# Attention scores from two half-height row tiles instead of one zero-padded stack, with a new instruction order

## The chip, the cores and the metric

The kernel runs on one Trainium2 chip, on its 8 cores; each core computes 8 of the 64 batch entries by itself, and nothing is exchanged between cores. The metric is the device time of the slowest core in microseconds. The texts use short names: PE is the matrix engine TensorE (PEld its weight loads), DVE VectorE, ACT ScalarE, POOL GpSimd, SP SyncE, which here only issues transfers.

## What is computed

One layer: cross attention over 256 positions with 8 heads of 8 channels, then a feed-forward block whose activations and weights are rounded to small blocks of 32 with a shared exponent. Cut to what matters here:

```python
def xattn(x, c):                      # per batch entry: 64 channels, 256 positions
    q, k, v = Wq @ x + bq, Wk @ c + bk, Wv @ c + bv
    q, k = rope(heads(q)), rope(heads(k))        # 8 heads, [256, 8] each
    scores = q @ k.T / sqrt(8)                   # [256, 256] per head
    return Wo @ (softmax(scores) @ heads(v)) + bo
x = x + xattn(layernorm(x), ctx)
x = x + ffn(layernorm(x))   # quantised x, gate and up, silu(gate) * up, quantised, down
```

## The kernel before

**Pairs, batches, tiles, units.** A core works on 4 pairs of batch entries (p). A pair fills 128 partitions with 2 x 64 channels. Each batch entry has 8 heads, taken as 4 tiles of 2 heads; a head of a batch is a unit, so there are 64 units (n), 8 to a batch.

**Exact scores in bfloat16.** q and k are cut into three bfloat16 parts (high, middle, low: first_rotation on DVE for pair 0, high_part and middle_part on ACT and cut_rest and cut_low on POOL for the others), and 6 products of parts make one score: 6 x 8 = 48 rows of contraction per head. q_stack holds, for each tile and each of its heads, 96 rows of which the other head's 48 are zero (set once by memset at line 1063); k_stack holds both heads' 96 rows. scores (line 546) makes a unit's [256, 256] scores as two matmuls over 96 rows, 256 columns each. head_max (854) takes their negated row maxima on DVE. When 8 units are done, cut_max cuts the maxima into three bfloat16 parts (4 small DVE steps), turn_max (607) transposes them on PE, evacuate_max (736) copies them, and load_max_rows (482) writes them by transfer as rows 96 to 98 of q_stack, beside rows of ones in k_stack (503). scores_t (560) then makes the transposed scores with the maximum already taken off, as one matmul over 99 rows and 512 columns (both heads) for each half of the keys. exp (718) on ACT writes the probabilities, pv (572) multiplies them with v and a column of ones, four heads side by side in 32 columns each.

**How the stacks are filled.** For pair 0, load_first_tiles (433, 435) moves rows from parts straight into the stacks, three issues a tile; SP issues tiles 0 and 2 of a batch, ACT tiles 1 and 3. For pairs 1 to 3, parts_out (460) writes the parts to a scratch in memory and load_stack (473, 475) reads them back, three issues a batch.

**Buffers.** Scores have two banks of PSUM (one for each head of a tile), so scores(n) waits for head_max(n - 2); transposed scores have two as well, so scores_t(n) waits for exp(n - 2). Projections, transposes, gate and up share three banks (M0, M1, M2).

**Order.** Every engine runs its instructions strictly in the order of one list of steps, AT, written out by hand: for each kind of work the step of each of its items. Within a step the kinds come in a fixed order. A waiting instruction holds up all that stands behind it on its engine. Weights of the feed-forward block are quantised in six chunks between the attention's work (w_amax 1034, w_power 1039, w_inverse 1044, w_add 398, w_round 1053 to 1060 on DVE; w_scaled 1188, w_subtract 1197, w_quant 1202 on POOL) and transposed on PE.

The two matmuls around which the change is made:

```python
nc.tensor.matmul(ps[:, S_BANK + hh, qt * T:(qt + 1) * T],              # scores, for qt in 0, 1
                 q_stack[0:STACK_ROWS, slot, hh, tile, qt * P:(qt + 1) * P],
                 k_stack[0:STACK_ROWS, slot, tile, :], start=True, stop=True)
nc.tensor.matmul(ps[:, T_BANK + kt, :], k_stack[0:SHIFT_ROWS, slot, tile, kt * P:(kt + 1) * P],
                 q_stack[0:SHIFT_ROWS, slot, :, tile, :], start=True, stop=True)   # scores_t
```

## Time and profile before

| | us |
|---|---|
| median of 3 runs (142.88 to 144.31) | 144.14 |
| the profiled execution's own time | 144.3 |
| its span on the slowest core (core 0) | 142.4 |
| spans of the 8 cores | 136.5 to 142.4 |
| DVE busy | 117.6 |
| PE busy | 103.3 |
| POOL busy | 80.5 |
| ACT busy | 76.4 |

The span runs from the first to the last instruction of core 0; the 1.9 us beside it lie around the program. Busy time of PE counts each matmul to the modelled end of its record, so neighbouring records overlap. Transfers are issued by SP and ACT; their issue takes time on that engine's queue, their landing comes later.

### The profile page before, as it was taken

The numbers are of one execution on the slowest core, as the hardware profiler recorded it, in microseconds if no ns is written. First come the engines' busy times: TensorE is split into PE (matmuls) and PEld (weight loads), VectorE is DVE, ScalarE is ACT, GpSimd is POOL, SyncE is SP. The second block draws the span as 40 slices with busy tenths as digits, with TensorE's granted clock in tenths as the row PEclk, the third lists the DMA queues.
The fourth block names the chain that finished last, engine by engine and source line by source line (L and its number), as shares of the span: only waits on it lengthen the run. The fifth ranks groups of instructions, "written<-read, shape, count | busy, mean of one in ns | idle before, by whom it ended". The sixth has DMA issues, their size and how long they took to land.

```text
span 142.4 us, 2260 instructions; the slowest of 8 cores (136.5 to 142.4 us)
## 1 busy us (share of the span) xinstructions
PE 103.3 (73%) x700; PEld 52.7 (37%) x704; DVE 117.6 (83%) x271; ACT 76.4 (54%) x148; POOL 80.5 (57%) x73
## 2 busy tenths in 40 slices
PE   0091721962899774998899999999899966647652
PEld 0180601831355221343544475543444442313330
DVE  5636997994387999999999999999969695999921
ACT  4005440453347765468777878896879835323130
POOL 7602179469973679276919868339168726246000
PEclk9999555598556999779999999999999999985555
DMA  5899944427543083330733120000000001010011
GB/s 90 200 296 239 357 188 62 78 37 150 119 134 96 2 163 70 100 115 6 157 76 102 39 86 0 0 6 5 3 0 2 5 0 37 0 37 0 2 37 37
DMA packets 12787, 11.15 MB, mean 78 GB/s; under 512 B 1371, under 2 KB 11099, under 8 KB 12775
## 3 DMA queue, kind: packets, MB, share of 16 engines
q1 hardware_dynamic: 11879, 10.62, 29.0%
q10 hardware_dynamic: 896, 0.39, 1.7%
q8 instruction: 5, 0.08, 0.2%
q14 instruction: 7, 0.06, 0.1%
HBM read 7.21 MB, written 2.88 MB: 71 GB/s over the span
## 4 chain that ended last, share of the span: by engine, by line
PE 33%; DVE 30%; ACT 9%; issue 9%; DMA 6%; POOL 5%; ACTq 4%; SPq 1%; POOLq 0%; DVEq 0%
DVE nm L854 11%; PE ps L560 6%; PE ps L546 6%; DMA tables_sb<-in_tables 6%; PE ps L572 5%; PE ps L588 5%; ACTq L433 3%; DVE w_raw L398 3%; ACT probs L718 2%; PE ps L648 2%; PE ps L631 2%; DVE hg L963 1%; POOL qk_rest L1178 1%; PE ps L666 1%; ACT tanh_sb L795 1%
## 5 line engine op out<-in xcount | busy, mean ns | idle before, releaser
L854 DVE TENSOR_REDUCE nm<-ps 128x2 f32<-128x512 f32 x64 | 41.4, 681 | 5.8 <-PE ps L546 5.5
L718 ACT ACTIVATE probs<-ps 128x512 f32<-128x512 f32 x64 | 35.7, 596 | 10.3 <-PE ps L560 9.5
L546 PE MATMUL ps<-k_stack,q_stack 96*128 96x256 bf16 x128 | 26.3, 300 | 10.6 <-DMA k_stack<-parts_sb 5.6
L560 PE MATMUL ps<-q_stack,k_stack 99*128 99x512 bf16 x64 | 23.3, 407 | 0.9 <-DMA q_stack<-nm_t 0.5
L546 PEld LDWEIGHTS ps<-k_stack,q_stack 96*128 96x128 bf16 x128 | 10.3, 104 | 26.5 <-DVE nm L854 10.8
L572 PE MATMUL ps<-probs,v_sb 128*32 128x256 f32 x256 | 19.2, 403 | 0.2 <-ACT o_sb L724 0.2
L1197 POOL TENSOR_TENSOR w_r<-w_raw,w_quanta 128x1024 bf16<-128x1024 f32 x6 | 12.8, 2128 | 5.7 <-DVE w_raw L398 5.7
L1202 POOL TENSOR_TENSOR w_q<-w_r,w_pow 128x1024 bf16<-128x1024 bf16 x6 | 12.2, 2037 | 4.0 <-DVE w_r L1060 4.0
L588 PE MATMUL ps<-xn,w_attn_sb 128*128 128x256 f32 x16 | 8.3, 622 | 6.5 <-POOL xn L1143 6.5
L404 POOL TENSOR_TENSOR y<-inter,inv 128x512 f32<-128x512 f32 x6 | 6.4, 1065 | 11.2 <-DVE inv L986 11.2
L1188 POOL TENSOR_TENSOR w_raw<-w_raw,w_inv 128x1024 f32<-128x1024 f32 x6 | 11.5, 1909 | 0.3 <-DVE w_inv L1044 0.3
L781 ACT CAST parts_sb<-qk 128x768 bf16<-128x768 f32 (+1 forms) x8 | 5.8, 778 | 8.6 <-issue 5.4
L1034 DVE TENSOR_REDUCE w_am<-w_raw 128x32 f32<-128x1024 f32 x6 | 7.2, 1213 | 3.4 <-DMA w_raw<-in_w_gate 3.3
L560 PEld LDWEIGHTS ps<-q_stack,k_stack 99*128 99x128 bf16 x64 | 6.1, 100 | 9.6 <-ACT probs L718 4.2
L572 PEld LDWEIGHTS ps<-probs,v_sb 128*32 128x32 f32 x256 | 6.3, 111 | 8.0 <-issue 5.0
L597 PE MATMUL ps<-w_attn_sb,c_in 128*128 128x128 f32 x16 | 3.5, 360 | 6.8 <-DMA c_in<-in_ctx 6.8
L764 ACT ACTIVATE qk_raw<-ps,tables_sb 128x256 f32<-128x256 f32 x8 | 3.3, 468 | 9.1 <-DMA tables_sb<-in_tables 8.7
L754 ACT COPY iq_t<-ps 128x512 bf16<-128x512 bf16 x8 | 4.7, 588 | 6.1 <-PE ps L657 6.0
L398 DVE TENSOR_TENSOR w_raw<-w_raw,w_quanta 128x1024 f32<-128x1024 f32 x6 | 7.9, 1323 | 0.0
L588 PE MATMUL ps<-c_in,w_attn_sb 128*128 128x256 f32 x16 | 7.9, 592 | 0.0
L1183 POOL TENSOR_TENSOR parts_sb<-qk_rest,parts_sb 128x512 bf16<-128x512 f32 x3 | 3.9, 1313 | 6.1 <-ACT parts_sb L788 6.1
L1138 POOL TENSOR_TENSOR rstd<-var,minus_half 128x1 f32<-128x1 f32 x4 | 3.0, 758 | 7.5 <-DVE var L849 7.5
(96 smaller groups left out, 204.2 us busy)
## 6 DMA issues: line engine op xcount, KB each, us to landing
parts_scratch<-parts_sb SPq DMA_DIRECT2D x12, 192.0 KB, 3.5
q_stack<-parts_scratch SPq DMA_DIRECT2D x12, 96.0 KB
k_stack<-parts_scratch SPq DMA_DIRECT2D x6, 192.0 KB
w_raw<-in_w_gate SPq DMA_DIRECT2D x2, 512.0 KB, 8.1
w_raw<-in_w_up SPq DMA_DIRECT2D x2, 512.0 KB, 10.6
w_raw<-in_w_down SPq DMA_DIRECT2D x2, 512.0 KB, 7.0
x_in<-in_x SPq DMA_DIRECT2D x4, 128.0 KB, 7.6
c_in<-in_ctx SPq DMA_DIRECT2D x4, 128.0 KB, 7.0
```

Source lines behind the costliest of these rows:

```text
L398: ops.tensor_tensor(y, y, w_quanta[:, c % 2, :], ALU.add).then_inc(done, 1)
L404: ops.tensor_tensor(blocks(y2[:, n, :]), blocks(inter[:, n, :]), spread(inv2[:, n, :], 16), ALU.mult).then_inc(done, 1)
L546: mm = nc.tensor.matmul(ps[:, S_BANK + hh, qt * T:(qt + 1) * T], q_stack[0:STACK_ROWS, slot, hh, tile, qt * P:(qt + 1) * P], k_stack[0:STA ...
L560: nc.tensor.matmul(ps[:, T_BANK + kt, :], k_stack[0:SHIFT_ROWS, slot, tile, kt * P:(kt + 1) * P], q_stack[0:SHIFT_ROWS, slot, :, tile, :], ...
L572: mm = nc.tensor.matmul(ps[32 * j:32 * j + 32, O_BANK, g * T:(g + 1) * T], v_sb[:, p % 2, kt, 8 * b + 4 * g + j, :], probs[:, quad % 2, j ...
L588: nc.tensor.matmul(ps[:, M0 + i // 2, (i % 2) * T:(i % 2 + 1) * T], w_qk[:, i, :], src, start=True, stop=True).then_inc(s_qkp, 1)
L718: nc.scalar.activation(probs[:, (n // 4) % 2, (n // 2) % 2, n % 2, :], ps[:, T_BANK + n % 2, :], ACT.Exp, scale=HD ** -0.5).then_inc(s_exp, 1)
L854: nc.vector.tensor_reduce(nm[:, b, NM.index("maximum"), at:at + NQ], ps[:, S_BANK + n % 2, :].rearrange("p (q k) -> p q k", q=NQ), AX.X, A ...
L1034: nc.vector.tensor_reduce(chunk(w_am, c, SCALES), blocks(chunk(w_raw, c)), AX.X, ALU.max, apply_absolute_value=True).then_inc(s_wam, 1)
L1188: nc.gpsimd.tensor_tensor(blocks(chunk(w_raw, c)), blocks(chunk(w_raw, c)), spread(chunk(w_inv, c, SCALES), SCALES), ALU.mult).then_inc(s_ ...
L1197: nc.gpsimd.tensor_tensor(w_r[:, c % 2, :], chunk(w_raw, c), w_quanta[:, c % 2, :], ALU.subtract).then_inc(s_wr, 1)
L1202: nc.gpsimd.tensor_tensor(blocks(chunk(w_q, c)), blocks(w_r[:, c % 2, :]), spread(chunk(w_pow, c, SCALES), SCALES), ALU.mult).then_inc(s_w ...
```

## The change

q and k of a head go into the same 48 rows of one tensor, stacks: head 0 of a tile at rows 0 to 47, head 1 at rows 64 to 111 (HEAD_SPAN is 64); q and k lie beside each other in the free dimension. There are no zero planes. The rows of maxima lie behind each head's own rows (48 to 50 and 112 to 114), with ones beside them in the k half, set by memset on DVE; the tile of ones and its transfer are gone.

scores stays two matmuls of 256 columns, now over 48 rows. scores_t makes one head's both halves of the keys: two matmuls of 256 columns over 51 rows, instead of one of 512 for both heads. Each transfer into the stacks carries q and k of a head: two issues a tile or a batch instead of three, in runs twice as long; parts and scratch are laid out so that each product's q and k parts are neighbours. The maxima are turned by two transposes of 24 columns instead of one of 48, copied as 24 x 256 instead of 48 x 128, and loaded by two transfers of 12 runs (one for each head of the tiles, each with its own semaphore) instead of one of 48. The list AT is new throughout; STEPS goes from 315 to 313. The diff, cut to its core:

```diff
-                for hh in range(2):
-                    eng.dma_start(q_stack[HEAD_ROWS * hh:HEAD_ROWS * (hh + 1), b, hh, tile, :],
-                                  parts[at + HD * hh:at + HD * (hh + 1), 0, 0:PRODUCTS, :]).then_inc(loaded, 16)
-                eng.dma_start(k_stack[0:STACK_ROWS, b, tile, :],
-                              parts[at:at + 2 * HD, 0, PRODUCTS:2 * PRODUCTS, :]).then_inc(loaded, 16)
+                for hh in range(2):
+                    own = parts[at + HD * hh:at + HD * (hh + 1), 0, :, :]
+                    eng.dma_start(stacks[HEAD_SPAN * hh:HEAD_SPAN * hh + HEAD_ROWS, b, tile].rearrange("r w t -> r (w t)"),
+                                  own.rearrange("d (r w) t -> d r (w t)", w=2)).then_inc(loaded, 16)
...
-            def load_max_rows(p, b):
+            def load_max_rows(p, b, hh):
+                at, own = HEAD_SPAN * hh + HEAD_ROWS, PARTS * TILES
                 sp.wait_ge(s_nme, 2 * p + b + 1)
...
+                    stacks[at:at + PARTS, (2 * p + b) % SLOTS, :, 0, :],
+                    nm_t[own * hh:own * (hh + 1), b, :]).then_inc(s_mxl[2 * p + b][hh], 16)
...
                 for qt in range(NQ):
                     mm = nc.tensor.matmul(ps[:, S_BANK + hh, qt * T:(qt + 1) * T],
-                                          q_stack[0:STACK_ROWS, slot, hh, tile, qt * P:(qt + 1) * P],
-                                          k_stack[0:STACK_ROWS, slot, tile, :], start=True, stop=True)
+                                          stacks[at:at + HEAD_ROWS, slot, tile, 0, qt * P:(qt + 1) * P],
+                                          stacks[at:at + HEAD_ROWS, slot, tile, 1, :], start=True, stop=True)
...
-                nc.tensor.matmul(ps[:, T_BANK + kt, :], k_stack[0:SHIFT_ROWS, slot, tile, kt * P:(kt + 1) * P],
-                                 q_stack[0:SHIFT_ROWS, slot, :, tile, :], start=True, stop=True).then_inc(s_st, 1)
+                for kt in range(2):
+                    mm = nc.tensor.matmul(ps[:, T_BANK + hh, kt * T:(kt + 1) * T],
+                                          stacks[at:to, slot, tile, 1, kt * P:(kt + 1) * P],
+                                          stacks[at:to, slot, tile, 0, :], start=True, stop=True)
+                mm.then_inc(s_st, 1)
...
-                nc.vector.memset(q_stack[:, 2 * i:2 * i + 2, :, :, :].bitcast(I32), 0).then_inc(s_clear, 1)
+                for at in (HEAD_SPAN // 2, HEAD_SPAN + HEAD_SPAN // 2):
+                    done = nc.vector.memset(stacks[at:at + HEAD_SPAN // 2, 2 * i:2 * i + 2, :, 1, :].bitcast(I32), ONES)
+                done.then_inc(s_ones, 1)
```

Of the list, the kinds that decide the first third (the others move too):

```diff
-    "parts_out": (35, 72, 115),
-    "stacks": (21, 27, 50, 52, 90, 98, 132, 153),
-    "load_max": (48, 71, 99, 124, 147, 168, 198, 226),
+    "parts_out": (41, 74, 117),
+    "stacks": (18, 21, 55, 56, 92, 105, 137, 161),
+    "load_max": (50, 51, 69, 70, 101, 103, 127, 131, 150, 153, 171, 174, 200, 204, 224, 226),
-    "project_qk": (4, 5, 13, 15, 30, 34, 43, 57),
-    "turn_max": (47, 68, 92, 111, 145, 165, 196, 225),
+    "project_qk": (4, 5, 18, 20, 37, 47, 69, 74),
+    "turn_max": (46, 67, 92, 118, 147, 169, 198, 221),
-    "evacuate_qk": (5, 6, 16, 19, 33, 44, 51, 75),
-    "first_tiles": (21, 34),
-    "high": (14, 27, 57, 98),
-    "middle": (20, 32, 65, 107),
+    "evacuate_qk": (5, 8, 21, 25, 48, 50, 73, 83),
+    "first_tiles": (18, 28),
+    "high": (12, 33, 63, 101),
+    "middle": (15, 36, 69, 107),
-    "w_add": (32, 79, 109, 131, 171, 198),
-    "normalise_x": (3, 12, 28, 42),
-    "low": (33, 68, 113),
-    "w_subtract": (37, 86, 120, 135, 174, 215),
-    "w_amax": (5, 13, 19, 20, 28, 58),
-    "first_rotation": (6, 11, 14, 15, 16, 17, 18),
+    "w_add": (33, 61, 74, 140, 177, 201),
+    "normalise_x": (3, 17, 33, 61),
+    "low": (38, 72, 113),
+    "w_subtract": (36, 64, 99, 142, 183, 205),
+    "w_amax": (5, 18, 19, 30, 36, 64),
+    "first_rotation": (9, 10, 12, 13, 14, 16, 17),
```

## Rows read from the trace of the kernel before

**Rows 1.** Busy time by stretch; columns: stretch, its length, each engine, PEclk, transfers.
```profile
0.00:25.90 25.90, 9.76 (x28) 7.24 (x29) 18.32 (x33) 6.91 (x16) 13.24 (x22) 0.78 0.76 200
25.90:45.30 19.40, 15.02 (x55) 8.19 (x55) 13.86 (x30) 8.84 (x18) 14.58 (x11) 0.68 0.48 108
45.30:76.50 31.20, 26.33 (x211) 11.19 (x208) 30.78 (x64) 21.43 (x42) 19.83 (x13) 0.95 0.38 89
76.50:98.60 22.10, 21.62 (x191) 11.18 (x193) 21.67 (x56) 18.01 (x36) 14.66 (x11) 1.00 0.08 23
98.60:110.80 12.20, 11.57 (x100) 5.20 (x103) 10.51 (x32) 10.54 (x22) 7.54 (x6) 1.00 0.01 3
110.80:142.40 31.60, 18.99 (x125) 9.72 (x126) 22.44 (x62) 10.70 (x19) 10.65 (x13) 0.76 0.05 17
sum 142.40, PE 103.29 PEld 52.72 DVE 117.56 ACT 76.43 POOL 80.49; mean PE 17.21 PEld 8.79 DVE 19.59 ACT 12.74 POOL 13.41
```

**Rows 2.** Chain of work that ended last: start, length, engine; first and last PE pieces.
```profile
76.52 0.39 PE ps L546 x2
...
98.58 0.45 PE ps L648 x2
```

**Rows 3.** Timeline up to the first maximum: start, length, engine, line, operation.
```profile
11.67 0.84 ACT L764 ACTIVATE qk_rot<-ps,tables_sb 128x256 f32<-128x256 f32 x2
...
13.64 0.84 SPq L453 DMA_DIRECT2D w_raw<-in_w_down  x2
...
14.15 1.22 DVE L1034 TENSOR_REDUCE w_am<-w_raw 128x32 f32<-128x1024 f32 x1
...
17.65 0.69 DVE L1030 TENSOR_TENSOR parts_sb<-qk_rest,parts_sb 128x512 bf16<-128x512 f32 x1
...
19.64 0.71 ACT L788 CAST parts_sb<-qk_rest 128x256 bf16<-128x256 f32 x2
...
20.50 1.49 SPq L433 DMA_DIRECT2D q_stack<-parts_sb  x2
...
22.03 0.64 SPq L435 DMA_DIRECT2D k_stack<-parts_sb  x1
...
24.38 1.03 PE L546 MATMUL ps<-k_stack,q_stack 96*128 96x256 bf16 x4 [5.57 <-DMA k_stack<-parts_sb]
...
25.94 1.27 DVE L854 TENSOR_REDUCE nm<-ps 128x2 f32<-128x512 f32 x2
```

**Rows 4.** Timeline around 32 to 41 us, all engines.
```profile
31.85 3.16 SPq L460 DMA_DIRECT2D parts_scratch<-parts_sb  x4
...
32.24 2.12 POOL L1197 TENSOR_TENSOR w_r<-w_raw,w_quanta 128x1024 bf16<-128x1024 f32 x1
...
34.95 1.22 PE L588 MATMUL ps<-xn,w_attn_sb 128*128 128x256 f32 x2 [2.67 <-POOL xn L1143]
...
37.83 2.75 DVE L854 TENSOR_REDUCE nm<-ps 128x2 f32<-128x512 f32 x4 [3.94 <-PE ps L546]
...
38.59 1.38 SPq L473 DMA_DIRECT2D q_stack<-parts_scratch  x2
```

**Rows 5.** Transfers by issue: KB each, median us from issue to landing.
```profile
w_raw<-in_w_down SPq DMA_DIRECT2D x2, 512.0 KB, 7.0
```

**Rows 6.** Groups of instructions: busy us, mean ns, idle time before them.
```profile
L398 DVE TENSOR_TENSOR w_raw<-w_raw,w_quanta 128x1024 f32<-128x1024 f32 x6 | 7.9, 1323 | 0.0
...
L1053 DVE TENSOR_SCALAR w_quanta<-w_raw 128x1024 int16<-128x1024 int16 x6 | 5.2, 861 | 0.9 <-POOL w_raw L1188 0.9
...
L736 ACT COPY nm_t<-ps 48x128 bf16<-48x128 bf16 x8 | 2.1, 258 | 5.3 <-PE ps L607 5.3
```

**Rows 7.** Timeline of PE from 95 to 99 us.
```profile
95.76 0.38 PE L560 MATMUL ps<-q_stack,k_stack 99*128 99x512 bf16 x1
96.06 0.64 PE L572 MATMUL ps<-probs,v_sb 128*32 128x256 f32 x8
96.64 0.39 PE L560 MATMUL ps<-q_stack,k_stack 99*128 99x512 bf16 x1
...
97.75 0.38 PE L560 MATMUL ps<-q_stack,k_stack 99*128 99x512 bf16 x1
97.97 0.38 PE L546 MATMUL ps<-k_stack,q_stack 96*128 96x256 bf16 x2
98.19 0.38 PE L560 MATMUL ps<-q_stack,k_stack 99*128 99x512 bf16 x1
```

More of the change, by code:

```diff
@@ L50 @@
 SLOTS = 4
-NM = ("maximum", "rest", "high", "middle", "low")
+NM = {"maximum": (0, 0), "rest": (0, 1), "high": (1, 0), "middle": (1, 1), "low": (1, 2)}
 BLOCK = 32
@@ L329, in xattn_ffn @@
         s_nme = sem("nm_evacuated")
-        s_mxl = [sem(f"max_rows_loaded{i}") for i in range(2 * PAIRS)]
+        s_mxl = [[sem(f"max_rows_loaded{i}_{hh}") for hh in range(2)] for i in range(2 * PAIRS)]
         s_st = sem("scores_t_ready")
@@ L605, in turn_max @@
                 take(M2, frees=(s_nme, 2 * p + b + 1))
-                upper_halves = nm[:, b, NM.index("high"):, :].rearrange("p r h -> p (r h)").bitcast(BF16)[:, 1::2]
-                nc.tensor.transpose(m2_bf[0:PARTS * NQ * HEADS, 0:P], upper_halves, ident[:, :]).then_inc(s_nmt, 1)
+                upper_halves = nm[:, b, 1].rearrange("p h r a -> p (h r a)").bitcast(BF16)[:, 1::2]
+                rows = 2 * PARTS * TILES
+                for qt in range(NQ):
+                    mm = nc.tensor.transpose(m2_bf[0:rows, qt * P:(qt + 1) * P], upper_halves[:, rows * qt:rows * (qt + 1)],
+                                             ident[:, :])
+                mm.then_inc(s_nmt, 1)
             def turn_out(p):
@@ L775, in high_part @@
                         for loaded in s_tile:
-                            act.wait_ge(loaded, 48)
+                            act.wait_ge(loaded, 32)
                     else:
                         act.wait_ge(s_scr[p - 3], 16 * TILES)
-                for w, to in ((0, Q_HIGH), (1, K_HIGH)):
-                    own = p == 0
-                    nc.scalar.copy(parts[:, p % 2, to.start + own:to.stop], repeated(qk[:, w, :], 3 - own)
-                                   ).then_inc(s_high, 1)
+                for w in range(2):
+                    to, times = (ALL_HIGH[w], 3) if p else (OTHER_HIGH[w], 2)
+                    nc.scalar.copy(parts[:, p % 2, to], repeated(qk[:, w, :], times)).then_inc(s_high, 1)
             def middle_part(p):
                 act.wait_ge(s_rest[p], 1)
-                for w, to in ((0, Q_MIDDLE), (1, K_MIDDLE)):
-                    own = p == 0
-                    nc.scalar.copy(parts[:, p % 2, to.start + own * to.step:to.stop:to.step],
-                                   repeated(qk_rest[:, w, :], 2 - own)).then_inc(s_mid, 1)
+                for w in range(2):
+                    to, times = (ALL_MIDDLE[w], 2) if p else (OTHER_MIDDLE[w], 1)
+                    nc.scalar.copy(parts[:, p % 2, to], repeated(qk_rest[:, w, :], times)).then_inc(s_mid, 1)
             def gate(p, n):
@@ L884, in cut_max @@
                     dve.wait_ge(s_nmh, n + 1)
-                    nm_subtract(b, "maximum", "high", nm[:, b, NM.index("rest"), :]).then_inc(s_nmr, 1)
+                    nm_subtract(b, "maximum", nm[:, b, 0, :, 1, :]).then_inc(s_nmr, 1)
                 elif stage == 2:
@@ L890, in cut_max @@
                     dve.wait_ge(s_nmm, n + 1)
-                    nm_subtract(b, "rest", "middle", nm_as_bf16(b, "low")).then_inc(s_nml, 1)
+                    nm_subtract(b, "rest", nm_as_bf16(b, "low")).then_inc(s_nml, 1)
             def heads_turned():
@@ L1214, in _ @@
                 nc.gpsimd.memset(v_sb[:, parity, :, :, :], 1.0).then_inc(s_zero, 1)
[L1215 removed]
+            nc.gpsimd.memset(nm[:, :, 1, :, :, :], 0.0).then_inc(s_zero, 1)
             for step in range(STEPS):
```

208 lines of the change are left out of this document (100 added, 108 removed), and 24 rows, old and new, of the table AT.

## The prediction, made before the changed kernel was run

> **What bounds the kernel now.** I read three views in this order: the table of stretches, the chain of work that ended last, and the timeline of the first 40 us. The stretches [rows 1] are cut at the first maximum, the first maximum of batch 2 (its 17th), the last maximum and the last exponential. VectorE (DVE) is busy 117.56 of 142.4 us. From 45.3 to 98.6 it works 30.78 + 21.67 = 52.45 of 53.3 us: nothing gets through there faster than DVE takes it. TensorE (PE) is nearly as full, and from 76.5 to 98.6 the chain runs over PE almost without a gap [rows 1, 2]. So in the middle two engines are at their limit, and PE work saved alone is worth nothing: DVE still has its list. What is free to win is DVE's idle time, 24.8 us in all: 7.6 before the first maximum, 5.5 between there and 45.3, 0.9 up to 98.6, and 10.9 in the last two stretches, which are a chain of latencies (one pair's output, norm, quantisation and feed-forward).
>
> The 7.6 at the start is a queue of causes [rows 3]. DVE's rotation of pair 0 ends at 17.65 + 0.69 = 18.34, with a weight maximum of 1.22 us standing in the middle of it (14.15). ScalarE (ACT) casts the middle parts only at 19.64, because evacuate_qk of pair 1 stands ahead and waits for PE. The stacks' transfers start at 20.50, each tile takes three issues on its queue (1.49 for two, 0.64 for the third), and the first score runs at 24.38, which is 1.7 after the last issue ended at 22.67. The first maximum is at 25.94.
>
> The 5.5 is mostly one hole [rows 4]: DVE waits 3.94 us until 37.83 for scores, PE stands in project_qk of pair 2 until 34.95, which waits for xn, and GpSimd (POOL) does xn only after weight_subtract (32.24, 2.12 us).
>
> **The change, part by part.**
>
> *Start.* The new order takes the weight maximum and the scalar work of other pairs out of DVE's rotation, and ACT has evacuate_qk of pair 1 behind the casts. From the second evacuation's end at 11.67 + 0.84 = 12.51 [rows 3]: product 0.7, sum 0.7, cast 0.4, rest 0.7, scales 0.2, cast 0.4, low part 0.7, so the low part is there at 16.4, against 20.5 for the first issue now. Two issues a tile instead of three: 1.4 us, then 1.7 of landing, makes 19.5. PE comes out of project_qk of pair 1 at about 20.3. But SP's queue still carries the last two weight chunks, issued at 13.64 to 14.48, with 7.0 us to landing [rows 3, 5], so they land near 21; what is issued behind them on the same queue hardly lands sooner. I take 21.6 for the first score (ends: 20.3 if the queue does not hold it, 24.4 if nothing is won) and, with the 0.6 that one score unit and its hand-over take, 22.2 for the first maximum: **-3.7** against 25.9. DVE's list ahead of it is two weight maxima shorter and fits in.
>
> *The hole.* normalise_x of pair 2 now stands ahead of weight_subtract on POOL, and ACT issues batch 1's tiles ahead of the casts of pair 1. I find nothing else late there, so DVE runs on: up to the 17th maximum it has its 13.86 of now [rows 1] plus about 5.0 of work that the order moves ahead (two weight maxima of 1.22, one weight_add of 1.32, a rounding of 0.86 [rows 3, 6], a second rounding and small ones), 18.9 us, which is 41.1. What is late next is batch 2's stack. Its parts end about 0.9 sooner (the cast on ACT can start 1.4 sooner, but the low part on POOL then stands behind weight_subtract, 2.12), so parts_out starts near 31.0 instead of 31.85 and the stack's issue near 37.7 instead of 38.59 [rows 4]; two issues of 1.4 in all, a landing that I estimate at 2.8 (the first tile's 1.7 is the lower end, double it for four tiles the upper) gives 41.9, and the maximum at **42.4** against 45.3. That is -2.9, with 3.5 us more of DVE's work already behind it.
>
> *The middle.* To the last maximum DVE needs 53.3 us now. The new order takes out of this stretch what it moved ahead: one weight_add (1.32), a rounding (0.86) and seven shorter ones that I put at 1.3 with their overlap, 3.5 in all. 53.3 - 3.5 = 49.8; 42.4 + 49.8 = **92.2** against 98.6.
>
> *PE.* Columns don't change: a unit was 2 x 256 or 1 x 512 columns and is 2 x 256 in both roles; 512 columns take 0.22 (97.75 to 97.97 [rows 7]). The 64 further weight loads lie under the matmul ahead, as those of scores do now: two matmuls of 256 with two loads (97.97) again take 0.22 to the next row's 98.19. New is the array's shape: scores use 64 rows, projections, transposes and feed-forward 128, pv 32 columns. By the two step lists PE changes shape 108 times instead of 44, and between the 17th and the last score 74 times instead of 28. What a change costs is shown for pv alone: from the score's start to pv's it is 0.30 (95.76 to 96.06) instead of 0.22, so 0.08 to 0.1 [rows 7]; I take 0.1, as both ways belong to one kind of switch. 46 x 0.1 = +4.6. Against this, two neighbouring units of different heads lie in different rows and different banks, as pv's four column tiles do, of which 8 matmuls take 0.58 [rows 7] where eight of 256 columns one after the other would take 0.88. A neighbour of the other head can save one matmul of 0.11 (the unit's second one runs beside the next unit's first); the list has 42 such pairs in this stretch: -4.6. So PE comes out at **0**, ends +12.0 (below) and -4.6; I take the middle, since neither end has a row of its own. PE has 53.3 - 47.95 = 5.4 us of idle time in this stretch [rows 1], so a small plus would be hidden by DVE.
>
> The Trainium skill, TensorE: Matmul & The Clock Gate (Part 3: Packing small matmuls), has matmuls in different row groups start some 4 ns apart; pv's rows agree for column tiles, and for row tiles no run here shows it yet.
>
> *Max rows.* turn_max makes two transposes (+0.06), evacuate_max copies 256 columns instead of 128 (0.258 now [rows 6]; +0.11), and load_max is two issues, the second some 0.7 behind the first. Behind SP's second issue nothing urgent waits. In the middle this is hidden by the scores of the next batch; for the last batch nothing covers it: **+0.9**.
>
> *At nothing:* DVE's memsets (4 of half the elements for 2), POOL's memset of ones and its transfer, both off the path and covered by the loads up to 11 us; the reduces of nm with other strides; 1 KB and 4 KB runs in the transfers where there were 512 B and 2 KB, which shorten landings at most.
>
> *Sum.* The last maximum moves by 92.2 - 98.6 = -6.4, the last batch's rows give back 0.9, and the last 43.8 us stay: -5.5. The profiled execution took 144.3 us around its span of 142.4; 144.3 - 5.5 = **138.8**. It stands at the median of the runs shown (144.14), so I don't shift it.
>
> **Rivals.**
>
> *A. Full drains (slower).* If each change of shape lets the array run empty and hides no weight load, it costs up to what a matmul's record is longer than its spacing (0.38 - 0.22 = 0.16 [rows 7]) plus a load of 0.1: 0.26. 46 x 0.26 = 12.0 on PE in the middle: 53.3 - 5.4 - about 6 of records' tails = 42 us of work become 54, and with the idle 5.4 as now 59.4; 42.4 + 59.4 + 43.8 + 0.9 + 1.9 = 148.4. For it: PE is already back to back from 76.5 [rows 2]. Against: the only switch in the trace costs 0.1. It decides from 0.17 a switch on, where PE's stretch reaches 55.3. The Trainium skill, TensorEngine Tiling (Array Packing), section Tiling Modes, says that changing the tiling mode drains the engine, which speaks against this change; the switches of pv agree that there is a price, and put it at 0.1.
>
> *B. Heads don't run side by side* (the change does not do that part). Then PE has +4.6 in the middle, of which the stretch from 76.5, where it has no idle time, feels about 34 switches, 3.4: 142.2. For it: each unit waits for its own bank to be read, so neighbours are seldom both ready.
>
> *C. The start gives most back.* The first tiles land behind the weights at 24 us, as now, or batch 2's stack stays at 44: only the hole's work is won, some 1.5 to 2: 142.5. For it: the weights' landing time.
>
> *D. The end gets shorter too.* 10.9 us of DVE idle time lie behind the last maximum, and the order there is new; 4 us of it make 134.8. Against: that part is one chain of dependent steps.
>
> **How the numbers follow.** Forecast 0.42 (137 to 140.5), A 0.16, B 0.15, C 0.13, D 0.14. 1% (1.4 us) is about what a measurement of this kernel can tell from no change. Faster by over 1% (below 142.7): the forecast, D, two thirds of B, a little under half of C: 0.71. Within 1%: rest of B, half of C, A with a small price: 0.14. Slower: 0.15. Low: 134.0, below D; high: 145.5, where most of A is left out. The likeliest case's own range is 137 to 140.5.
>
> **What would show it.** First score near 21.6 and first maximum near 22.2; no hole of 4 us on DVE before 45; batch 2's first maximum near 42.4, the last near 92; DVE with under 1.5 us idle between these. scores and scores_t rows of different heads starting a few ns apart, and 0.3 instead of 0.22 where a projection or transpose follows a score. Wrong if the first score stays at 24, if PE's busy share rises while DVE's idle time in the middle does, or if a gap of more than 0.17 stands at each change of shape.

## The result, and the profile after

The changed kernel takes 147.6 us (median of 4 runs, 147.42 to 147.76) against 144.2 of the kernel before, run beside it on the same chip: ratio 1.0245, 95% interval [1.020, 1.029]. Forecast were 138.8 us and a gain. Executions in which one die ran longer at a lower clock, or which took over 1.5% more than the fastest of their kernel, are left out of the times and ratios that follow, unless it is said.

The spans of the profiled execution by core (the slowest sets the time; the mean clocks of cores 0 and 1 say nothing, as these have no clock record before 50 us; core 2 has none before 20 us):

```profile
core 1: 140.9 us, clock 0.944
core 2: 145.7 us, clock 0.791
core 5: 144.2 us, clock 0.801
core 7: 140.8 us, clock 0.806
```

In the kernel before they lay between 136.5 (core 1) and 142.4 (core 0, the one whose rows the prediction used). The stretches of the slowest core after, cut at the first, the 17th and the last maximum and the last exponential as in [rows 1], and at 76.5 (columns as there):

```profile
0.00:22.60 22.60, 8.48 (x24) 5.99 (x24) 15.16 (x34) 6.70 (x15) 7.99 (x17) 1.00 0.79 231
22.60:43.50 20.90, 14.78 (x56) 5.79 (x56) 19.11 (x39) 8.85 (x18) 19.39 (x16) 0.52 0.43 97
43.50:76.50 33.00, 30.68 (x230) 12.71 (x230) 24.87 (x54) 20.51 (x39) 19.63 (x13) 0.68 0.33 79
76.50:99.40 22.90, 21.63 (x223) 10.23 (x218) 22.43 (x57) 19.05 (x38) 14.42 (x9) 1.00 0.13 31
99.40:114.10 14.70, 13.51 (x124) 5.54 (x127) 11.91 (x35) 12.69 (x25) 9.47 (x10) 1.00 0.01 3
114.10:145.70 31.60, 20.59 (x124) 10.87 (x123) 22.68 (x60) 9.69 (x18) 10.37 (x11) 0.69 0.05 17
```

Core 7, which runs the same list and was level with core 2 at 43.5 us, cut at 71.0, where VectorE has the same 54 instructions behind it:

```profile
43.50:71.00 27.50, 24.89 (x226) 11.53 (x230) 24.50 (x54) 20.06 (x38) 19.66 (x13) 0.91 0.41 92
71.00:94.10 23.10, 21.99 (x225) 10.25 (x218) 22.62 (x57) 19.27 (x39) 14.40 (x9) 1.00 0.13 33
94.10:108.80 14.70, 13.72 (x126) 5.55 (x127) 11.89 (x35) 12.71 (x25) 9.46 (x10) 1.00 0.01 3
```

Three things are to be seen. The stretch behind the 17th maximum takes 33.0 us at a granted clock of 0.68 on core 2 and 27.5 at 0.91 on core 7: VectorE does the same 24.9 and 24.5 us in it, and TensorE is busy 5.8 us longer. That parts the two cores. The stretch from the start of the last maximum to the start of the last exponential is 14.7 on both; on core 0 before it was 11.7 (the 12.2 of [rows 1] run to the end of that exponential), and ScalarE does 12.7 us there in 25 instructions instead of 10.0 in 22. And the start is shorter (22.6 against 25.9).

The page's line of the granted clock in 40 slices (3.6 us each; 9 is 2.4 GHz, 5 is 1.2 GHz), of the kernel before (core 0):

```profile
PEclk9999555598556999779999999999999999985555
```

and after (core 2):

```profile
PEclk9999997555555595556999999999999998557655
```

TensorE stays at its lower level from 23.5 to 50.8 and from 54.2 to 67.8 us; before, it came back to the upper one at 28 and at 45, and fell once more from 58.8 to 62.2, as it did between 53 and 62 us on four other cores of that execution. The groups that answer to the maxima and to [rows 6]:

```profile
L855 DVE TENSOR_REDUCE nm<-ps 128x2 f32<-128x512 f32 x64 | 41.9, 686 | 11.6 <-PE ps L541 11.3
L739 ACT COPY nm_t<-ps 24x256 bf16<-24x256 bf16 x8 | 2.9, 357 | 5.3 <-PE ps L607 5.2
```

VectorE waits 11.3 us for scores (5.5 before). In the chain that ended last PE now has 53% (33% before).

The price of a shape change and the two heads' running beside each other, answering to [rows 7], on PE of core 1 at the upper clock:

```profile
77.26 0.27 PE L541 MATMUL ps<-stacks 48*128 48x256 bf16 x1
77.46 0.64 PE L570 MATMUL ps<-probs,v_sb 128*32 128x256 f32 x8
...
79.47 0.40 PE L556 MATMUL ps<-stacks 51*128 51x256 bf16 x4
79.71 0.38 PE L541 MATMUL ps<-stacks 48*128 48x256 bf16 x2
80.02 0.23 PE L607 MATMUL ps<-ident,nm 128*24 128x128 bf16 x1
```

Four matmuls of 256 columns, two heads, take 0.24 (79.47 to 79.71) where one after the other they would take 0.44; the first of either head start 7 ns apart. From the start of a unit's last score matmul to pv it is 0.20 (to 77.46): 0.11 for the matmul and 0.09 for the change of shape. The next unit's two matmuls take 0.31 to the transpose of another shape: 0.22 and 0.09 for the change.

### The profile page after: what moved, and what is told of

It is laid out like the page before. It is cut to its first block, busy times and chain, and to the rows that moved or that the text cites. A ratio compares the mean times of both kernels' runs of the same rounds, so it can differ in the third digit from the quotient of the medians.

```text
span 145.7 us, 2405 instructions; the slowest of 8 cores (140.8 to 145.7 us)
## 1 busy us (share of the span) xinstructions
PE 109.7 (75%) x772; PEld 51.1 (35%) x776; DVE 116.2 (80%) x273; ACT 77.5 (53%) x148; POOL 81.3 (56%) x72
## 4 chain that ended last, share of the span: by engine, by line
PE 53%; DVE 20%; issue 9%; DMA 7%; ACT 5%; POOL 2%; SPq 1%; POOLq 1%; DVEq 0%
PE ps L570 11%; PE ps L541 11%; DVE nm L855 8%; PE ps L586 8%; PE ps L556 8%; DMA c_in<-in_ctx 4%; DMA stacks<-parts_sb 3%; PE ps L650 3%; PE ps L668 3%; DVE w_raw L394 2%; PE ps L680 2%; PE ps L633 2%; ACT iq_t L757 2%; DVE w_am L1037 2%; PE ps L619 1%
## 5 line engine op out<-in xcount | busy, mean ns | idle before, releaser
L855 DVE TENSOR_REDUCE nm<-ps 128x2 f32<-128x512 f32 x64 | 41.9, 686 | 11.6 <-PE ps L541 11.3
L541 PE MATMUL ps<-stacks 48*128 48x256 bf16 x128 | 25.4, 329 | 8.9 <-DVE nm L855 6.9
L556 PE MATMUL ps<-stacks 51*128 51x256 bf16 x128 | 21.6, 299 | 1.5 <-ACT probs L720 1.4
L570 PE MATMUL ps<-probs,v_sb 128*32 128x256 f32 x256 | 22.5, 441 | 0.1
L541 PEld LDWEIGHTS ps<-stacks 48*128 48x128 bf16 x128 | 7.7, 100 | 24.2 <-DVE nm L855 12.7
L586 PE MATMUL ps<-xn,w_attn_sb 128*128 128x256 f32 x16 | 9.3, 683 | 5.3 <-POOL xn L1148 5.3
L556 PEld LDWEIGHTS ps<-stacks 51*128 51x128 bf16 x128 | 7.2, 99 | 14.2 <-issue 6.9
L796 ACT ACTIVATE tanh_sb<-ps 128x512 f32<-128x512 f32 x8 | 4.8, 601 | 7.2 <-PE ps L650 7.2
L1143 POOL TENSOR_TENSOR rstd<-var,minus_half 128x1 f32<-128x1 f32 x4 | 2.3, 580 | 10.6 <-DVE var L850 10.6
L406 POOL TENSOR_TENSOR iq<-r,pow 128x512 bf16<-128x512 fp8e4 x6 | 6.7, 1130 | 2.4 <-DVE r L996 2.4
```

Source lines behind the costliest of these rows:

```text
L406: ops.tensor_tensor(blocks(iq[:, n, :]), blocks(r2[:, n, :]), spread(pow2[:, n, :], 16), ALU.mult).then_inc(done, 1)
L541: mm = nc.tensor.matmul(ps[:, S_BANK + hh, qt * T:(qt + 1) * T], stacks[at:at + HEAD_ROWS, slot, tile, 0, qt * P:(qt + 1) * P], stacks[at: ...
L556: mm = nc.tensor.matmul(ps[:, T_BANK + hh, kt * T:(kt + 1) * T], stacks[at:to, slot, tile, 1, kt * P:(kt + 1) * P], stacks[at:to, slot, ti ...
L570: mm = nc.tensor.matmul(ps[32 * j:32 * j + 32, O_BANK, g * T:(g + 1) * T], v_sb[:, p % 2, kt, 8 * b + 4 * g + j, :], probs[:, quad % 2, j ...
L586: nc.tensor.matmul(ps[:, M0 + i // 2, (i % 2) * T:(i % 2 + 1) * T], w_qk[:, i, :], src, start=True, stop=True).then_inc(s_qkp, 1)
L855: nc.vector.tensor_reduce(nm[:, b, 0, n % 2::2, 0, (n % 8) // 2], ps[:, S_BANK + n % 2, :].rearrange("p (q k) -> p q k", q=NQ), AX.X, ALU. ...
```

## The experiments

The theory formed on this: **clock** (scores in 48 rows leave TensorE at its lower level). Rivals: **order** (the new step lists cost by themselves) and **shape** (the array's changes of shape cost far more than 0.1 us).

### Layout and order apart

The first kernel has the new layout and the step lists (`AT`) of before, the second the old layout and the new lists:

```diff
 # layout alone: after.py with before's AT
-    "load_max": (48, 71, 99, ...),
+    "load_max": (48, 48, 71, 71, 99, 99, ...),
 # order alone: before.py with after's AT
-    "load_max": (50, 51, 69, 70, ...),
+    "load_max": (51, 70, ...),
```

> The row-tiled stacks, scores and maximum rows of the changed kernel, run in the step lists of the kernel before (each maximum row's load made into two in the same step). Theory 'clock' (scores in 48 rows, two heads beside each other, leave TensorE's clock at its lower level): the granted clock stays near 0.5 for most of 25 to 45 us here too, where before it is back at 1.00 from 28 to 35 us on core 0; VectorE waits for scores, time 143 to 148 us. Rival 'order' (the new step lists put projections ahead of scores, and that alone costs the time): the clock does what it does in the kernel before, time 141 to 144.5. Rival 'shape' (each change of the array's shape costs far more than the 0.1 us seen): 147 or more at a granted clock like before's.

> The stacks and scores of the kernel before (96 rows with zero planes, three transfers a tile) run in the step lists of the changed kernel (of each pair of steps for the maximum rows the second is kept). Theory 'clock': the granted clock returns to 1.00 in pieces between 25 and 45 us as in the kernel before and the middle, from the 17th maximum to the last, takes 50 to 53 us; time 139 to 144, the upper end if the third transfer of a tile holds the start. Rival 'order': the middle takes 55 us or more and the time is 147 or more. Rival 'shape': as 'clock', since few shape changes are left here.

Layout alone: 147.6 us (one execution; three others took 151.4 to 156.2; there is no interval), all eight cores between 143.6 and 145.8. Order alone: 145.2, ratio 1.014 [1.008, 1.021], cores 140.4 to 142.2. Neither theory alone gave both: each half makes the kernel slower. On the median core of the profiled executions the layout alone costs 4.8 us, the order alone 1.4. The events by kernel (us to the start of the nth maximum, max, and exponential, exp), as medians over the eight cores of the profiled execution, worked out from the traces (runs told below among them):

| | max 1 | max 17 | max 64 | exp 1 | exp 9 | exp 17 | exp 41 | exp 64 | end | cores |
|---|---|---|---|---|---|---|---|---|---|---|
| before | 25.3 | 43.2 | 95.8 | 38.9 | 49.9 | 63.1 | 86.1 | 107.5 | 139.6 | 136.5–142.4 |
| layout alone | 25.0 | 42.8 | 100.1 | 38.2 | 51.7 | 64.8 | 90.1 | 112.6 | 144.4 | 143.6–145.8 |
| order alone | 23.8 | 44.1 | 95.1 | 40.3 | 53.1 | 62.9 | 86.5 | 109.3 | 141.0 | 140.4–142.2 |
| both (after) | 22.7 | 43.6 | 95.3 | 39.6 | 53.6 | 63.5 | 87.1 | 110.0 | 141.6 | 140.8–145.7 |
| order alone, held to pv | 23.2 | 43.9 | 94.9 | 39.5 | 52.9 | 62.7 | 86.3 | 109.1 | 140.9 | 139.4–142.4 |
| new start, old rest | 23.0 | 43.5 | 96.7 | 39.9 | 53.2 | 64.1 | 87.0 | 108.4 | 140.4 | 138.8–141.0 |

With the layout alone the clock stays down on every core from somewhere between 32 and 38 us to somewhere between 62 and 65. The stretch from the 17th maximum to 75 us, core 7 (columns as above):

```profile
42.70:75.00 32.30, 30.14 (x231) 12.64 (x232) 29.14 (x62) 20.94 (x40) 19.04 (x12) 0.64 0.38 88
```

and on core 6 of the kernel before, same order:

```profile
44.30:75.00 30.70, 26.83 (x220) 11.55 (x219) 30.35 (x66) 22.40 (x44) 22.76 (x13) 0.99 0.39 92
```

### Is it the rows in use?

Fillers are matmuls over a tile of ones whose result is overwritten. Here two stand ahead of each of scores 0 to 19, into pv's bank; in the second kernel with 48 rows:

```diff
+    for i in range(2):
+        nc.tensor.matmul(ps[:, O_BANK, :], filler[:, 0:P], filler[:, :], start=True, stop=True)
 # second kernel
+        nc.tensor.matmul(ps[:, O_BANK, :], filler[0:48, 0:P], filler[0:48, :], start=True, stop=True)
```

> The changed kernel, with two matmuls of 128 rows by 512 columns of ones ahead of each of scores 0 to 19; they write the bank of pv, which its first pv overwrites, and they give nothing to the result. Each takes 0.43 us at the lower clock and 0.22 at the upper. Theory 'clock': the granted clock is at 1.00 for most of 25 to 48 us; the 17th maximum comes at 41 to 43.5 and the last one 50 to 52 us later, time 139 to 143. Rival 'order': the clock may rise, but the middle still takes 55 us; time 147 or more. Rival 'shape': 40 more shape changes, slower than the changed kernel by what the fillers and changes take, 149 to 154.

> As the run with full fillers, with the same columns and count, but each filler uses 48 rows only, one behind another in the same rows; they give nothing to the result. If it is the rows in use that set the clock: it stays near 0.5 from 25 to 48 us, the fillers take 0.86 us a unit, and the time is 149 to 156. If it is TensorE's idle time that sets it: the clock rises as with full fillers and the time equals that run's within 1 us.

With 128 rows 148.5 us, ratio 1.037 [1.003, 1.071]; with 48 rows 155.2, 1.093 [1.075, 1.111]. The first time lies where "order" and "shape" had it and not where "clock" did, as the upper clock did not last (below); the second lies where it was put for the rows in use. The clock itself does in both what "clock" said. With 128-row fillers, core 0:

```profile
25.00:35.00 10.00, 9.31 (x45) 3.45 (x43) 9.66 (x21) 4.33 (x9) 9.26 (x8) 1.00 0.25 50
```

With 48-row fillers, core 0:

```profile
25.00:35.00 10.00, 9.99 (x35) 4.28 (x32) 8.27 (x19) 3.95 (x8) 8.11 (x7) 0.50 0.32 67
```

TensorE busy throughout with 48-row matmuls is granted 1.2 GHz, and 2.4 GHz with 128-row ones between them: not idle time, the rows make the difference between these two kernels, which differ in nothing else. The upper clock up to 43 us brought nothing for the 17th maximum, which is at 43.5 on the median core with it and at 43.6 without. And about where the fillers end, the clock falls again (on six cores between 41 and 44 us, on a seventh at 52).

What this second fall costs can be read within the one execution. From the first to the ninth exponential, cores 5 and 7, whose clock stayed up over it, took 11.2 us; the six where it fell took 14.1 to 15.7. Core 5 had 2.4 GHz from 35.9 to 124.6 us; from its first to its ninth exponential, and from its 17th to its last maximum:

```profile
44.80:56.10 11.30, 10.14 (x66) 3.85 (x64) 11.06 (x20) 8.66 (x18) 10.05 (x7) 1.00 0.19 38
48.50:97.70 49.20, 46.59 (x453) 21.47 (x452) 47.28 (x111) 39.54 (x76) 34.10 (x22) 1.00 0.29 67
```

The program, its order and its changes of shape are the same on all eight cores. The second row is the stretch that was forecast at 49.8.

### The clock held through the middle

The same fillers, and one more ahead of scores up to 31 and of the first 18 scores_t, in all four combinations:

```diff
     wait(pe, s_max, n - 1)
+    if 20 <= n < 32:
+        fill(S_BANK + hh, 1)
 # scores_t
     wait(pe, s_exp, n - 1)
+    if n < 18:
+        fill(T_BANK + n % 2, 1)
```

> The changed kernel with the fillers carried on until TensorE is dense by itself: two of 128 rows by 512 columns ahead of each of scores 0 to 19 as before, and one ahead of each of scores 20 to 31 and of the first 18 scores_t, written to the bank that the unit itself then overwrites; they give nothing to the result. Theory 'clock': granted clock 1.00 from 22 us to the feed-forward on every core; the steps from the first exponential to the ninth fall from 13 to 11 us, all cores end within 1 us of one another at 138.5 to 140, time 140.5 to 142. Rival 'order': with the clock held at 1.00 the cores still end at 140.8 or later, as the changed kernel's undisturbed ones do, time 142.5 to 144.5.

> The kernel before with the same fillers ahead of scores 0 to 17 (two each), scores 18 to 31 and the first 18 scores_t (one each); they give nothing to the result. Theory 'clock': granted clock 1.00 from 25 to 115 us, every core ends as its best core does now (136.5), time 138 to 140. If the fillers' own 0.22 us a unit is felt on the path as much as the clock saves: 142 to 145.

> The row-tiled layout in the order of the kernel before, with the same fillers; they give nothing to the result. Theory 'clock': the 5 us that the layout alone cost come back, cores at 136 to 139, time 138 to 141, within 1 us of the kernel before with fillers. Rival 'shape': with the clock held the layout is still 3 us or more behind the kernel before with fillers.

> The layout of the kernel before in the new step lists, with the same fillers; they give nothing to the result. Theory 'clock' alone: cores at 138 to 139.5, near the kernel before with fillers. Rival 'order': cores at 139.5 to 141, 2 us or more behind the kernel before with fillers, whichever layout runs in it.

Old layout: 145.6 in the old order (1.011 [1.007, 1.015]) and 146.6 in the new (1.016 [1.006, 1.026]). New layout: 157.8 in the old order (1.095 [1.080, 1.111]) and 156.4 in the new (1.084 [1.068, 1.099]). So the fillers here cost more than the clock gives, and these four don't price the clock. What they price is the shape. PE of core 3 of the changed kernel with fillers, at the upper clock:

```profile
50.22 0.39 PE L571 MATMUL ps<-stacks 51*128 51x256 bf16 x2
50.54 0.39 PE L536 MATMUL ps<-filler 128*128 128x512 bf16 x1
50.86 0.39 PE L571 MATMUL ps<-stacks 51*128 51x256 bf16 x2
51.18 0.39 PE L536 MATMUL ps<-filler 128*128 128x512 bf16 x1
51.50 0.39 PE L554 MATMUL ps<-stacks 48*128 48x256 bf16 x2
```

and of core 3 of the old layout in the same order with the same fillers:

```profile
49.92 0.38 PE L575 MATMUL ps<-q_stack,k_stack 99*128 99x512 bf16 x1
50.14 0.38 PE L541 MATMUL ps<-filler 128*128 128x512 bf16 x1
50.36 0.38 PE L575 MATMUL ps<-q_stack,k_stack 99*128 99x512 bf16 x1
50.58 0.38 PE L541 MATMUL ps<-filler 128*128 128x512 bf16 x1
```

0.32 a step against 0.22 for the same columns: a change of shape costs 0.10 us, each way. With the fillers the traces of the new layout hold 80 more changes (192 against 112; in the old layout the fillers add none). That is 8 us of the 10 to 12 between the layouts here; 2.4 to 3.4 were between them without fillers. The price is the prediction's 0.1; at the 68 additional changes of the list (112 against 44 in the traces) it is 7 us of TensorE's time in all. The Trainium skill, TensorEngine Tiling (Array Packing), section Tiling Modes, says that a change of tiling mode drains the engine: these rows agree that it costs, and give the size.

Then the fillers placed to run in TensorE's waits: ahead of the waits of scores 0 to 19, of turn_max of batch 1, of the first projection of pair 3 and of the first pv.

```diff
+    if quad == 0:
+        fill(O_BANK, 2)
     pe.wait_ge(s_exp, 4 * quad + 4)
```

> The changed kernel with two fillers (128 rows by 512 columns, they give nothing to the result) ahead of the waits of scores 0 to 19, of turn_max of batch 1, of the first projection of pair 3 and of the first pv, all into pv's bank: they run in TensorE's waits, where it stood between 41.9 and 44.2 us, and hold the clock over the 5.5 us of TensorE's list from 44.2 to 49.7 that all cores of the changed kernel ran at 0.50. Theory 'clock': from the first to the ninth exponential 11 to 12 us instead of 13.4, 17th exponential at 61 to 62.5 (63.5), no core falls again between 50 and 68, time 142 to 144. Rival 'the shape changes and the order do it': 13 us or more there at a granted clock of 1.00, time 146 or more.

> The layout of the kernel before in the new step lists, with the same fillers at the same places; they give nothing to the result, and add no shape change here. Theory 'clock': first to ninth exponential 11 to 12 us instead of 13.0, 17th exponential 61 to 62 (62.9), median core at 139 to 140 (141.0), time 141.5 to 143.5. Rival: the clock is up and the stretch stays at 13: then the order holds it, not the clock.

Old layout: 144.2 us, cores 139.4 to 142.4; new layout: 155.0 (one execution), with one core at 152.9 and the others from 142.8 to 147.2. The kernel before beside them took 141.2 to 145.5 (seven executions, median 144.1), and there is no interval. The trace of the new layout is of another execution, of 155.8 us. In the stretch where they part, core 6, new layout:

```profile
42.00:52.00 10.00, 10.00 (x31) 3.10 (x34) 6.54 (x10) 3.53 (x8) 6.74 (x4) 0.51 0.14 27
```

old layout:

```profile
42.00:52.00 10.00, 9.02 (x57) 4.62 (x57) 8.98 (x15) 5.49 (x12) 8.75 (x6) 1.00 0.39 90
```

Same list, same fillers: with 96-row scores TensorE keeps 2.4 GHz on seven of eight cores, with 48-row scores it falls to 1.2 on seven of eight, is busy without a pause, and VectorE gets 6.5 us of work done in place of 9.0. So the layout loses the clock and the clock costs the time: "clock" holds for what the layout costs. (A part of the difference is the fillers' own: in the new layout they bring 30 more changes of shape, 142 against 112, some 3 us at 0.10, in the old one none.)

For what the order costs the median core, these runs decide less than they seem to. In the old layout the clock is now at 1.00 from 21 to 29 us on, and the stretch from the first to the ninth exponential takes 13.2 us as it did without fillers (13.0). That is the outcome named for the rival, by which the order holds the stretch at either clock. On core 6 it reads

```profile
38.90:52.10 13.20, 10.72 (x63) 5.08 (x64) 12.08 (x21) 8.69 (x18) 11.82 (x8) 1.00 0.43 105
```

against core 1 of the kernel before:

```profile
36.80:48.20 11.40, 10.56 (x59) 4.46 (x58) 10.03 (x20) 7.91 (x16) 7.33 (x7) 0.74 0.35 90
```

VectorE has 2.05 us more to do in it. But the same order took 11.3 us at 1.00 on core 5 of the first run with fillers, in the new layout. The run here has six more fillers in that stretch, 1.3 us at 0.22, and they did not all fall into waits: on core 6 TensorE waits for nothing between 43.9 and 51.4 us. The one core of the new layout that kept 1.00 with these six (core 5) took 12.6 instead of 11.2. So the fillers took back at least 1.3 us of what the clock gave, and that the order holds the stretch at either clock is not shown; where the other 0.6 us of the old layout come from stays open.

### Holding the clock by other means

> The changed kernel with four fillers (128 rows by 512 columns, they give nothing to the result) ahead of the projections of pairs 2 and 3 and of the first three turn_max, in the bank that the unit takes anyway: TensorE is in its 128-row shape there, so no shape change is added. Theory 'clock': TensorE comes back to 1.00 earlier than 48 us and does not fall between 50 and 68 on any core; slowest core 140 to 142, time 142 to 144. If it is not the clock: the four fillers, 0.9 to 1.7 us at each of seven places, make every core later, time 147 to 150.

```diff
     take(M0 + half, frees=(s_qke, 4 * p + 2 * half + 2))
+    if p > 1:
+        fill(M0 + half, 4)
```

160.4 us, cores 147.6 to 159.0. The rival's outcome, further out than it was put (147 to 150): the fillers ran at the lower clock, 1.7 us at a place, in front of work that was waited for, and the clock came up to stay a while only at 32 to 42 us and fell again at 42 to 45. It says nothing more on the clock.

### Where the new order loses

> The changed kernel with the loads of batch 0's maximum rows issued by ScalarE right behind their copy (SP has four issues of parts_out ahead of them), and the first two scores_t moved from behind scores 15 to ahead of scores 13 on TensorE. Theory 'the exponentials set the end': the first exponential comes at 37 to 38 instead of 39.6 (median core) and the end moves with it by 1 us or more. Rival 'the maxima set the end' (as the prediction had it): the first exponential comes sooner and the last maximum, 95.3 on the median core, and the end stay within 0.5 us.

```diff
+    if 2 * p + b == 0:
+        for hh in range(2):
+            load_max_rows(act, p, b, hh)
 # scores_t
-        57, 58, 59, 61, 62,
+        53, 53, 59, 61, 62,
```

149.4 us, 1.038 [1.026, 1.050]. The first exponential of the median core came at 39.0 (39.6), the ninth later, 54.6 (53.6). Neither theory: the first exponential doesn't pull the end.

> The layout of the kernel before; the first 108 steps of the new lists (to the 16th exponential), and what is then left in the order of the lists before. No filler. Theory 'the new order pays behind': from the 41st to the last exponential 21.4 us as in the kernel before instead of 22.8, from the last maximum to the last exponential 11.7 instead of 14.2; median core 139.5, time 141.5 to 143.5. Rival: what the new order does later has to be done all the same, the stretch stays over 22.3 and the time at 145.

How its lists were made, of which the kernel holds the numbers (a step of the new lists up to 108, what is left in the order of the old ones):

```python
{k: tuple(x if x <= 108 else 109 + old[k][i] for i, x in enumerate(new[k])) for k in new}
```

144.0 us, beside the same executions of the kernel before (141.2 to 145.5, median 144.1), so no gain is shown; cores 138.8 to 141.0, the median core at 140.4 against 139.6. From the 41st to the last exponential 21.4 us on every core, as before, instead of 22.8; from the last maximum to the last exponential 11.7 instead of 14.2. "The new order pays behind" holds, though the ninth to the 17th exponential give part of it back (11.0 instead of 9.8). With the fillers in addition nothing more is won (143.5, cores 138.8 to 141.6), so the two don't add:

> As the run with the new start and the old rest, with the fillers up to the first pv; they give nothing to the result. If both theories hold, their gains add: median core 138 to 138.5, slowest 139.5, time 140 to 142, ahead of both kernels. If the fillers are in the way: no better than without them.

The trace after has a gap in the exponentials, ACT of core 7:

```profile
43.27 0.60 ACT L720 ACTIVATE probs<-ps 128x512 f32<-128x512 f32 x1
...
47.80 0.84 ACT L767 ACTIVATE qk_raw<-ps,tables_sb 128x256 f32<-128x256 f32 x2 [0.84 <-PE ps L586]
50.12 1.72 ACT L720 ACTIVATE probs<-ps 128x512 f32<-128x512 f32 x3 [1.48 <-PE ps L556]
```

so three units were moved over it, in the changed kernel and in the mixture:

```diff
-    scores_t 5, 6, 7 at 75, 76, 80; exp 5, 6, 7 at 77, 79, 82
+    scores_t 5, 6, 7 at 63; exp 5, 6, 7 at 66, 66, 67
```

> The changed kernel with scores_t and the exponentials 6 to 8 of batch 0 moved ahead of batch 2's first scores on TensorE (from behind the projections of pair 3), so that they no longer stand behind batch 2's stack, turn_max and the projections: ScalarE had no exponential from 43.3 to 50.1 us. Theory 'the order holds the exponentials there': the ninth exponential comes 2 to 3 us sooner (53.6 on the median core) and the last one 1 to 3 us sooner; a core whose clock stays up ends at 138.5 to 139.5 instead of 140.8. Rival: what then follows is held by VectorE's maxima and the pace of PE all the same, the last exponential moves by less than 0.5 us.

> The layout of the kernel before with the new start and the old rest, and the same three scores_t and exponentials moved. Theory 'the order holds the exponentials there': ninth exponential at 50 to 51.5 (53.2), median core at 138 to 139 (140.4), time 141 to 142.5, ahead of both kernels. Rival: median core at 140 or more, time 143.5 or more.

The rival's outcome in both: the ninth exponential stays at 53.6 (changed kernel) and moves to 54.4 (mixture), whose time is 147.3, 1.017 [1.011, 1.024]. The profile of the changed kernel so arranged is of an execution of 147.2 us. Its time is 145.6, 1.010 [1.005, 1.014], less than the 1.0245 without it, with a median core at 141.9, not faster than 141.6: none of its eight cores in the profile fell to 1.2 GHz between 55.2 and 120 us, where cores 2 and 3 of the changed kernel did. That it is fewer disturbed cores, and not a shorter list, is argued from one profile.

### A version ahead of both, and what the end's clock is worth

> The kernel before with one filler (128 rows by 512 columns, gives nothing to the result) ahead of each of scores 0 to 17, and two ahead of TensorE's units of the feed-forward from turn_out of the last pair on, written to a scores bank that is no longer used. Theory 'clock': the granted clock stays at 1.00 from 27 to 45 us and does not fall again behind it, since the 96-row scores kept it up on the cores that had it; 17th maximum 41.5 to 43, stretch to the last one 51.3 on all cores, and the end, 32.0 us after the last exponential now, takes 29.5 to 31 with the clock up; time 137 to 141. If the fillers stand in the way: 144 to 147, with the end at 32 or more.

```diff
+    if n < 18:
+        fill(O_BANK, 1)
 # step loop, ahead of the units of the last feed-forward
+    if step in tail:
+        pe.wait_ge(s_max, 64)
+        fill(S_BANK, 2)
```

143.0 us, ratio 0.994 [0.990, 0.998], between its two forecasts: the only one of these whose interval is ahead of the kernel before, by half a per cent. The clock mostly stayed up between 31 and 46 us, where it had fallen before, and fell for 3 to 10 us between 46 and 62 instead. The end reads, core 6:

```profile
107.20:139.20 32.00, 25.23 (x178) 13.10 (x179) 22.73 (x63) 11.34 (x20) 11.22 (x13) 1.00 0.05 18
```

The clock is 1.00 instead of the 0.76 of [rows 1], and the length is 32.0 as without fillers. That is two effects of one size and not a clock that costs nothing. The last transposes and the last projection on TensorE, core 6 of the kernel before, at 1.2 GHz:

```profile
132.08 0.58 PE L657 MATMUL ps<-ident,iq 128*128 128x128 bf16 x4 [1.71 <-DVE out_sb L1000]
134.79 1.87 PE L666 MATMUL ps<-down_t,iq_t 128*128 128x256 bf16 x8 [0.77 <-ACT iq_t L754]
```

and core 6 here, at 2.4 GHz:

```profile
133.17 0.38 PE L668 MATMUL ps<-ident,iq 128*128 128x128 bf16 x4 [1.28 <-DVE out_sb L1015]
135.47 1.03 PE L677 MATMUL ps<-down_t,iq_t 128*128 128x256 bf16 x8 [0.34 <-ACT iq_t L769]
```

These pieces are on the chain that ends last, and with a second pair of transposes they are 1.2 us shorter at the upper clock. Ahead of them the fillers stand on that chain: from the last exponential to the first of these rows it is 26.0 us here and 24.8 before.

## Why the prediction was wrong

It was a sum of three terms, 42.4 + 49.8 + 44.7 = 136.9, and 1.9 around the span. Core 7 after has 43.5 + 50.6 + 46.7 = 140.8; core 2 has 43.5 + 55.9 + 46.3 = 145.7.

- **Start: right on all cores but one.** The weights' last chunk landed at 21.2 us on core 2 (forecast near 21), the first score ran at 22.1 (21.6), the first maximum came at 22.6 (22.2; 22.4 to 23.9 on seven cores). On core 5 that chunk landed at 24.7 and the first maximum came at 26.4, which is what rival C named; it puts that core at 144.2, the second slowest.
- **The hole: nearly.** Batch 2's first scores ran at 41.6 on core 7 (forecast for the stack 41.9). The 17th maximum came 1.1 later than 42.4, since VectorE still had a weight maximum until 43.6; its busy time up to there, 19.1 on core 2, was forecast as 18.9.
- **The gain was counted against the wrong core.** 25.9 and 45.3 are the slowest core's. Over the eight cores of before the first maximum came at 24.3 to 25.9 and the 17th at 41.4 to 45.3, median 43.2. What looked like 2.9 us to win was won already on the better cores. The 53.3 us of the middle hold a fall of the clock too (58.8 to 62.2 us); cores 1, 2 and 6, which had none there, took 51.3.
- **The middle, 49.8: this is the step that failed.** It was VectorE's list, less what the order moves ahead, with TensorE's work hidden behind it. That list is even shorter (47.3 us busy on core 2 against 52.45), but VectorE waits for scores: 2.9 us on core 7, whose clock is up from 48.6 us on and which takes 50.6, and 8.0 us on core 2, which takes 55.9: TensorE, at 1.2 GHz, is the bound. Core 5 of the first run with fillers, at 2.4 GHz throughout, takes 49.2 with 1.3 us of such waits (forecast were under 1.5). All of TensorE's durations were taken from rows at 1.00, the term "PE at 0" was right at that clock alone, and no term and no rival held the clock, though [rows 1] shows 0.78 and 0.68 ahead of the middle.
- **PE at 0, at 2.4 GHz: right, with some luck.** A change costs 0.09 to 0.10, and the heads do run side by side. There are 112 changes and not 108 (78 and not 74 in the middle), and a pair of units saves 0.20 in the rows shown and not 0.11; how many of the 42 pairs did so was not counted. On cores whose clock does not fall again behind 53 us the changed kernel ends as order alone does: 140.8 and 140.4 on the best. Rivals A (from 0.17 a change) and B fall.
- **Max rows, +0.9: right.** The last maximum to the last exponential took 0.5 (new order) and 0.8 (old order) longer with the new layout.
- **"The last 43.8 us stay": wrong on every core.** With the 0.9 of the max rows the sum has 44.7 there; the eight cores took 46.0 to 46.7. The last maximum was taken for the milestone that the end follows. The new order runs the maxima ahead and leaves more of ScalarE's and TensorE's work between the last maximum and the last exponential (14.2 with the order alone, 11.7 again with the old rest). The end follows the last exponential, by 30.9 to 32.6 us on every core of every run.
- **Rival C** had the effect right on the other cores too, by another cause: the start's gain is gone by the first exponential (39.6 after, 40.3 with order alone, 38.9 before), though the first score ran at 22.1.

So, slowest core against slowest core, the order costs 1.0 us (145.2 against 144.2) and the layout another 2.4 (147.6), the latter through the slowest core: in the new order an undisturbed core ends as it does with the old layout, and the slowest ends at 145.7 instead of 142.2, on the clock that 48-row scores lose. In the old order the layout puts all eight cores back. Of the order's cost, the part behind the 41st exponential is the order's own (22.8 us instead of 21.4, at the upper clock on either side). How much of the rest is the clock is not shown: with order alone it was at 1.2 GHz for most of the time up to 48 to 51 us. Open is also why the cores differ in when the clock falls. What a core of the changed kernel would do with 2.4 GHz throughout can be estimated. Core 5 of the first run with fillers took 98.9 us from its first exponential to its end, where the changed kernel's cores without a second fall take 100.8 to 101.7; from the 39.6 of the median core that makes 138.5. Two cores of that kernel ended at 137.9 and 138.0 in an execution that has no profile.

## What to carry to other kernels

Price TensorE's work at both of its clocks, and ask of each change that gives the array fewer rows to work with what the granted clock will do; with eight cores the time is that of the core it falls on worst. Read the milestones on all cores before counting a gain: the slowest core's profile holds its own disturbance, which a change does not remove. And tie the sum to the event that the end really follows (here the last exponential), since work brought forward elsewhere only moves the gap. A filler that holds the clock is work as well: where the time stays the same with it, look for what it took back before calling the clock worth nothing.

## What the hardware showed that was not expected

- 48-row matmuls without a pause (9.99 of 10 us busy) were granted 1.2 GHz, a mixture with 128-row ones (9.31 of 10) 2.4 GHz; 96-row scores kept the upper clock where 48-row ones in the same list lost it.
- One program's cores part by the clock alone: 11.2 us from the first to the ninth exponential where it stayed at 2.4 GHz, 14.1 to 15.7 where it fell to 1.2, in one execution. The gain is easily hidden: in the last feed-forward 1.2 us of it were taken back by the fillers that held the clock.
- Units of two heads in different rows do better than one matmul saved for each neighbour: four of 256 columns in 0.24 us.
